# Nearest tap of the query and key convolutions: scaled by ScalarE, added by GpSimd, with the folds moved on TensorE

**Trace summary.** How to read it: one execution, slowest core, us unless ns; L and a number is a source line. 1 busy time by engine, 2 the same in 40 slices (tenths; PEclk the granted TensorE clock), 3 DMA queues, 4 the chain that set the end, 5 groups by cost and what they waited for, 6 DMA issues and landing times. The chain is left out here.

```text
span 382.5 us, 7819 instructions; the slowest of 8 cores (377.5 to 382.5 us)
## 1 busy us (share of the span) xinstructions
PE 321.3 (84%) x2994; PEld 204.8 (54%) x2994; DVE 253.6 (66%) x622; ACT 184.1 (48%) x361; POOL 188.6 (49%) x274
## 2 busy tenths in 40 slices
PE   2999898998999997999997789887897678399555
PEld 1334673444564554646775656665766564278422
DVE  0655117495756679560379999999979798046875
ACT  1446665464777795353046444454254532134042
POOL 6587997587994766731206122234825000267401
PEclk9998898898999999999999699999999999769966
DMA  7999900070000000500004981110130003100000
GB/s 172 260 317 297 239 0 1 20 216 0 0 2 0 0 4 4 215 0 2 0 4 109 288 306 32 31 36 25 30 84 2 1 29 56 27 4 3 1 2 27
DMA packets 21582, 27.20 MB, mean 71 GB/s; under 512 B 10152, under 2 KB 18600, under 8 KB 19880
## 3 DMA queue, kind: packets, MB, share of 16 engines
q1 hardware_dynamic: 21016, 26.63, 24.6%
q10 hardware_dynamic: 528, 0.07, 0.1%
HBM read 24.64 MB, written 2.03 MB: 70 GB/s over the span
## 5 line engine op out<-in xcount | busy, mean ns | idle before, releaser
L433 PE MATMUL xa_wide<-xa_wk,xa_ctxT 128*128 128x512 f32 x128 | 65.8, 644 | 7.4 <-DMA xa_wk<-in_L_xattn_Wk 7.4
L523 ACT ACTIVATE xa_sq<-xa_wide 128x1024 f32<-128x1024 f32 (+1 forms) x38 | 38.9, 1022 | 29.7 <-PE xa_wide L433 26.4
L718 POOL TENSOR_TENSOR xa_rk<-xa_rk,top_minus_half 128x16 f32<-128x16 f32 x16 | 47.1, 2946 | 1.3
L995 POOL TENSOR_TENSOR da_pairs<-da_prod 128x256 f32<-128x256 f32 x32 | 22.6, 727 | 44.3 <-DVE da_prod L1503 44.2
L568 DVE TENSOR_REDUCE xa_ssk<-xa_sq 128x8 f32<-128x1024 f32 x32 | 38.7, 1212 | 6.5 <-ACT xa_sq L523 6.4
L433 PEld LDWEIGHTS xa_wide<-xa_wk,xa_ctxT 128*128 128x128 f32 x128 | 23.8, 204 | 29.3 <-issue 27.5
L1180 PE MATMUL da_banks<-da_xnT,da_wvg 128*128 128x256 f32 x128 | 30.5, 385 | 8.1 <-ACT dw_wq L1433 6.1
L1481 DVE SCALAR_TENSOR_TENSOR da_kq<-da_banks,dw_taps,da_kq 128x248 f32<-128x248 f32 (+2 forms) x96 | 37.0, 455 | 0.3 <-ACT da_kq L1376 0.3
L1140 POOL TENSOR_TENSOR da_pairs<-da_pairs,dw_wq 128x512 f32<-128x512 f32 x8 | 10.1, 1268 | 44.8 <-ACT da_pairs L1441 44.8
L1180 PEld LDWEIGHTS da_banks<-da_xnT,da_wvg 128*128 128x128 f32 x128 | 23.3, 190 | 13.1 <-ACT dw_wq L1433 5.8
L600 DVE CUSTOM_DVE_ANT_0 xa_ssb<-xa_scores,xa_rkb 128x257 f32<-128x257 f32 x32 | 13.6, 424 | 24.7 <-issue 18.6
(11 more groups left out here) (274 smaller groups left out, 689.6 us busy)
## 6 DMA issues: line engine op xcount, KB each, us to landing
dw_wk<-in_L_xattn_Wq SPq DMA_DIRECT2D x1, 2048.0 KB, 14.7
xa_wo<-in_L_xattn_Wo SPq DMA_DIRECT2D x1, 2048.0 KB, 22.7
dw_wq<-in_L_attn_Wq SPq DMA_DIRECT2D x1, 2048.0 KB, 11.2
dw_wk<-in_L_attn_Wk SPq DMA_DIRECT2D x1, 2048.0 KB, 8.7
da_wo<-in_L_attn_Wo SPq DMA_DIRECT2D x1, 2048.0 KB, 12.5
da_wvg<-in_L_attn_Wv SPq DMA_DIRECT2D x1, 2048.0 KB, 19.4
da_wvg<-in_L_attn_Wg SPq DMA_DIRECT2D x1, 2048.0 KB, 20.8
dw_wk<-in_L_ffn_w_T SPq DMA_DIRECT2D x2, 704.0 KB, 7.8
```

What stands on the lines that cost most here:

```text
L433: mm = pe.matmul(out, ctxT[:, use[1], i * P:(i + 1) * P], wk[:, cols], start=True, stop=True)
L523: act.activation(sq[0:rows, n % 2, :], values, ACT.Square).then_inc(s_sq, 1)
L718: pool.tensor_tensor(rk[:, at, :], rk[:, at, :], minus_half[:, 0:H], ALU.pow).then_inc(s_rk, 1)
L995: pool.tensor_tensor(pairs[:, k % 2, q, :], prod[:, q % 2, 0, :], prod[:, q % 2, 1, :], ALU.add).then_inc(s_half, 1)
```

**Old kernel.**

| | us |
|---|---|
| median of 3 runs (range) | 391.21 (383.2 to 391.25) |
| profiled execution | 384.27 |
| its span on the slowest core | 382.5 (8 cores: 377.5 to 382.5) |
| PE, PEld, DVE, ACT, POOL busy over the span | 321.3, 204.8, 253.6, 184.1, 188.6 |
| mean granted clock of TensorE, by core | 0.934 to 0.945 |

**Computes.**

```python
x = x + cross_attention(layernorm(x), ctx)            # x is (64, 32, 256)
x = x + delta_attention(layernorm(x))                 # the part that the change touches
x = x + ternary_feed_forward(layernorm(x))

def _short_conv(x, w):                                # K = 4 taps, causal, one filter for each channel
    xp = pad(x, K - 1 zeros ahead in time)
    return silu(depthwise_conv(xp, w))                # y[t] = w3 x[t] + w2 x[t-1] + w1 x[t-2] + w0 x[t-3]

q = _short_conv(hidden @ Wq, conv_q)                  # 16 heads of 128 channels; k and v likewise
k = _short_conv(hidden @ Wk, conv_k)
q = q * rsqrt(sum(q * q)) * SCALE ; k = k * rsqrt(sum(k * k))
S = S * exp(g_t); delta = beta_t (v_t - k_t S); S = S + k_t delta; o_t = q_t S      # 32 steps in time
y = rmsnorm(o * silu(gate)) @ Wo
```

**Patch.** From the second pair on, ScalarE writes the tap one step back, scaled, from the bank to a new buffer `shifted`; VectorE adds the two taps further back (4 operations for each of query and key in place of 6), and GpSimd adds `shifted` to `kq`, one step in time later, in one operation for queries and one for keys. SiLU now waits for GpSimd, and the ScalarE work on the next pair's query bank stands ahead of it. The projection of the queries stands ahead of the folds on TensorE's queue. The first pair is worked as before. The bank is released as before by the last tap of VectorE.

```diff
@@ -876,6 +876,7 @@
     PROJ, ABC, GRAM, GSUM, OUT, YS = 0, 2, 3, 5, 6, 7
     SSQ = 256
     TAPS = 6
+    FAR = 4
     SLOTS = 4
     WARM = 26
 
@@ -903,6 +904,7 @@
     kq = m.sb("kq", [P, SLOTS, BB, 2, T])
     kx = m.sb("kx", [P, 2, BB, 2, T])
     qsq = m.sb("qsq", [P, 2, TB])
+    shifted = m.sb("shifted", [P, 2, BB, T])
     E = m.sb("E", [P, 2, 4, 2, P])
     prod = m.sb("prod", [P, 2, 2, TB // 2])
     pairs = m.sb("pairs", [P, 2, 4, TB // 2])
@@ -942,6 +944,7 @@
     s_pv, s_pg, s_tap3v, s_tapv, s_vs, s_vT, s_v, s_sg = (
         m.sem(n) for n in ("pv", "pg", "tap3v", "tapv", "vs", "vT", "v", "sg"))
     s_raw = m.sem("raw")
+    s_copy, s_near = m.sem("copy"), m.sem("near")
     s_o, s_z, s_zsq, s_ssz, s_den, s_rs, s_y, s_acc, s_iq = (
         m.sem(n) for n in ("o", "z", "zsq", "ssz", "den", "rs", "y", "acc", "iq"))
 
@@ -977,6 +980,14 @@
 
         return (GRAM, OUT)[q % 2] + f
 
+    def tapped(k, j):
+
+        return TAPS * (j + 1) if k == 0 else 2 * TAPS + FAR * (2 * (k - 1) + j + 1)
+
+    def copied(k, j):
+
+        return 2 * (2 * (k - 1) + j + 1)
+
     def pair_bank(k, j):
 
         return OUT + j if k == 1 else PROJ + j
@@ -994,6 +1005,13 @@
         pool.wait_ge(s_prod, 4 * k + q + 1)
         pool.tensor_tensor(pairs[:, k % 2, q, :], prod[:, q % 2, 0, :], prod[:, q % 2, 1, :], ALU.add).then_inc(s_half, 1)
 
+
+    def add_near(pool, k, j):
+
+        pool.wait_ge(s_tap, tapped(k, j))
+        pool.wait_ge(s_copy, copied(k, j))
+        buf = kq[:, k % SLOTS, :, 1 - j, 1:T]
+        pool.tensor_tensor(buf, buf, shifted[:, j, :, 0:T - 1], ALU.add).then_inc(s_near, 1)
 
     def y_bank(k, q):
 
@@ -1119,8 +1137,12 @@
             assert n == DECAY_STEPS + PART_STEPS
             pool.memset(bd[:, :, :], 0.0).then_inc(s_cleared, 1)
             pool.wait_ge(early.s_small, early.SMALLS)
+            add_near(pool, 1, 0)
+            add_near(pool, 1, 1)
             for k in range(K8):
                 for q in range(4):
+                    if q % 2 == 0 and k + 2 < K8:
+                        add_near(pool, k + 2, q // 2)
                     add_halves(pool, k, q)
                     if k >= K8 // 2 and q % 2:
                         pool.wait_ge(s_wo, 16)
@@ -1183,7 +1205,7 @@
 
             def project_qk(k, j):
                 if k > 1:
-                    pe.wait_ge(s_tap, TAPS * (2 * (k - 1 if k > 2 else 0) + j + 1))
+                    pe.wait_ge(s_tap, tapped(k - 1 if k > 2 else 0, j))
                 elif k == 0:
                     pe.wait_ge(early.s_w[j], 16)
                 project(pair_bank(k, j), wqk[j], k, s_pq)
@@ -1197,7 +1219,7 @@
                 if k or q > 1:
                     pe.wait_ge(s_prod, 4 * k + q - 1)
                 elif q == 1:
-                    pe.wait_ge(s_tap, TAPS * 4)
+                    pe.wait_ge(s_tap, tapped(1, 1))
                 for b in range(4):
                     for g2 in range(2):
                         for f in range(2):
@@ -1231,7 +1253,7 @@
                 if k == 0:
                     pe.wait_ge(s_wvg[0], 16)
                 if k < 2:
-                    pe.wait_ge(s_tap, TAPS * (2 * K8 - 1 + k))
+                    pe.wait_ge(s_tap, tapped(K8 - 1, k))
                 elif k < 4:
                     pe.wait_ge(s_prod, 4 * K8 - 1)
                     pe.wait_ge(s_iq, 1)
@@ -1283,10 +1305,10 @@
                 for k in now(LAG_SCAN):
                     if k:
                         spread_decays(k, 1)
+                for k in now(0):
+                    project_qk(k, 0)
                 for k in sums(s):
                     sum_halves(k)
-                for k in now(0):
-                    project_qk(k, 0)
                 for k in now(LAG_GRAM):
                     pe.wait_ge(s_qsq, k + 1)
                     pe.wait_ge(s_prod, 4 * k + 1)
@@ -1376,6 +1398,12 @@
                     act.activation(kq[:, k % SLOTS, B * h2:B * h2 + B, 1 - j, :],
                                    banks[:, pair_bank(k, j), two(h2)].rearrange("p (b t) -> p b t", t=T),
                                    ACT.Copy, scale=taps[:, 4 * j + 3, 2 * k + h2:2 * k + h2 + 1]).then_inc(s_tap3, 1)
+                if k:
+                    wait(act, s_near, 2 * (k - 2) + j + 1 if k > 1 else 0)
+                    for h2 in range(2):
+                        act.activation(shifted[:, j, B * h2:B * h2 + B, :],
+                                       banks[:, pair_bank(k, j), two(h2)].rearrange("p (b t) -> p b t", t=T),
+                                       ACT.Copy, scale=taps[:, 4 * j + 2, 2 * k + h2:2 * k + h2 + 1]).then_inc(s_copy, 1)
 
 
             last_taps(0, 0)
@@ -1396,11 +1424,14 @@
                     gram_out(k)
                 for k in now(LAG_TAP):
                     own_kq = kq[:, k % SLOTS, :, :, :]
-                    for j in range(2):
-                        act.wait_ge(s_tap, TAPS * (2 * k + j + 1))
-                        act.activation(own_kq[:, :, 1 - j, :], own_kq[:, :, 1 - j, :], ACT.Silu).then_inc(s_kq, 1)
                     if 0 < k < K8 - 1:
                         last_taps(k + 1, 0)
+                    for j in range(2):
+                        if k == 0:
+                            act.wait_ge(s_tap, tapped(k, j))
+                        else:
+                            act.wait_ge(s_near, 2 * (k - 1) + j + 1)
+                        act.activation(own_kq[:, :, 1 - j, :], own_kq[:, :, 1 - j, :], ACT.Silu).then_inc(s_kq, 1)
                     if k > 1:
                         act.wait_ge(s_gram, 4 * (k - 1))
                         act.wait_ge(s_ssq, k - 1)
@@ -1467,14 +1498,14 @@
                                           op0=ALU.max, op1=ALU.add))
             assert n == DECAY_STEPS
 
-            def add_taps(buf, bank, row, k, ready, first, count, between=iter(())):
+            def add_taps(buf, bank, row, k, ready, first, count, between=iter(()), nearest=1):
 
                 src = banks[:, bank, :].rearrange("p (b t) -> p b t", t=T)
-                for d in range(1, 4):
+                for d in range(nearest, 4):
                     for h2 in range(2):
-                        at = 2 * (d - 1) + h2
+                        at = 2 * (d - nearest) + h2
                         bs = slice(B * h2, B * h2 + B)
-                        if d == 1:
+                        if d == nearest:
                             dve.wait_ge(first[0], first[1] + 1)
                         else:
                             dve.wait_ge(ready, count + at - 1)
@@ -1532,7 +1563,9 @@
                     if k > 1:
                         scan_decays(k, 0)
                 for k in now(LAG_TAP):
-                    add_taps(kq[:, k % SLOTS, :, 1, :], pair_bank(k, 0), 0, k, s_tap, (s_tap3, 4 * k + 1), TAPS * 2 * k)
+                    add_taps(kq[:, k % SLOTS, :, 1, :], pair_bank(k, 0), 0, k, s_tap,
+                             (s_copy, copied(k, 0) - 1) if k else (s_tap3, 1),
+                             tapped(k - 1, 1) if k else 0, nearest=2 if k else 1)
                 if LAG_SCAN <= s <= LAG_SCAN + 1:
                     scan_decays(s - LAG_SCAN, 0)
                 for k in now(LAG_GRAM):
@@ -1542,7 +1575,9 @@
                     if k:
                         scan_decays(k, 1)
                 for k in now(LAG_TAP):
-                    add_taps(kq[:, k % SLOTS, :, 0, :], pair_bank(k, 1), 4, k, s_tap, (s_tap3, 4 * k + 3), TAPS * (2 * k + 1))
+                    add_taps(kq[:, k % SLOTS, :, 0, :], pair_bank(k, 1), 4, k, s_tap,
+                             (s_copy, copied(k, 1) - 1) if k else (s_tap3, 3),
+                             tapped(k, 0), nearest=2 if k else 1)
                     if k == K8 - 1:
                         dve.wait_ge(s_beta, 16)
                         dve.tensor_scalar(beta[:, :], beta[:, :], 1.0, None, ALU.add).then_inc(s_sig, 1)
```

**After the run.** The edit saved 1.6% of the run time.

| | before | changed |
|---|---|---|
| median of 4 runs | 387.20 us | 378.31 us |
| range | 382.92 to 391.25 | 376.45 to 386.67 |
| profiled execution | 384.27 | 378.86 |
| spans of the 8 cores in it | 377.5 to 382.5 | 369.8 to 377.1 |

The ratio of changed to before is 0.9837, with a 95% interval of 0.9802 to 0.9873: faster, by 1.3 to 2.0%. (The ratio leaves out executions in which one die ran at a lower clock; the medians do not.)

The account below looks back on a forecast made before the run. VectorE was taken to bound the stage, with TensorE next; seven pairs at 0.9 us, 6.3 us less about half a microsecond, gave close to 6 us off 383.2 and 384.27 us: 378 us, range 373 to 386 us.

Parts of the forecast that it names:

- VectorE bounds the stage, the ceiling is 1.54 us a pair, 10.8 us in all: VectorE, busy 72.15 of the stage's 75 us, loses four taps a pair: at most 1.54 us a pair, 10.8 over seven.
- What is added lands on engines with room, and the later SiLU does not reach the chain: Per pair, ScalarE copies (1.9 us at most) and two GpSimd adds (about 1.4 us each) fit; later SiLU delays nothing.
- TensorE is next, so a pair shrinks by less than 1.54 us: In mid-stage TensorE's own work, about 8.3 us a pair, exceeds VectorE's remaining 7.7 us and limits the gain.
- The size: 0.9 us a pair, from two waits of TensorE, 0.63 and 0.29 us: TensorE waits for VectorE 0.92 us in a 9.24 us mid-stage pair, so each full step shrinks by 0.9 us.
- Seven pairs at 0.9 us, little lost on the way, all of it arriving at the end: Over the stage, 6.3 us less about half a microsecond of mutual waits, close to 6 us, reaches the kernel's end.
- The other side: each GpSimd add in the chain, 392 us: 14 GpSimd adds with SiLU behind cost 19.6 us against 10.8 saved, about 392 us; slower by over 2% had chance 0.11.

**Why the prediction came out right, and which of its terms were off.**

The prediction was 378 us, 6 us under the kernel before; measured were 378.31 us and a ratio of 0.9837 (0.9802 to 0.9873). The cause of the gain is the relief of VectorE: it was busy for 18.43 of 18.5 us over two pairs, four of its twelve tap operations per pair went away, and a pair of heads fell from 9.25 to 8.01 us. The gain stops there because TensorE is as full. The mechanism was right; that the total came so near is in part luck, as two terms were off in opposite directions.

**VectorE bounds the stage, the ceiling is 1.54 us a pair, 10.8 us in all.** Right. The busy time of VectorE's query and key taps fell from 37.0 to 26.2 us.

**What is added lands on engines with room, and the later SiLU does not reach the chain.** Right. The GpSimd add took 1.25 us (1.4 were estimated from an add half as wide, 727 ns). With the nearest tap left out, and so without these copies and adds, a pair still took 8.01 us, and the cores at full clock had a median span of 374.0 us against 372.8.

**TensorE is next, so a pair shrinks by less than 1.54 us.** Right, and shown from both sides. Taking 1.54 us more off VectorE, by leaving out the farthest tap too, brought 0.35 us a pair, halving TensorE's projections alone brought 0.30, and both together 1.60.

**The size: 0.9 us a pair, from two waits of TensorE, 0.63 and 0.29 us.** This term was too small: the pair shrank by 1.24 us, and TensorE's floor is not 8.3 us but 7.7 (measured with the farthest tap left out too). Two things were missing from it. First, the wait of 0.63 us stands in the first pair after the late steps on the slowest core; from the next pair on it is 0.78 us there, as on every core. In the kernel before, core 4:

```profile
243.93 1.99 PE L1180 MATMUL da_banks<-da_xnT,dw_wk 128*128 128x256 f32 x8 [0.78 <-DVE da_kq L1481]
...
248.62 1.99 PE L1180 MATMUL da_banks<-da_xnT,dw_wq 128*128 128x256 f32 x8 [0.29 <-DVE da_kq L1481]
```

So TensorE waited 0.78 + 0.29 = 1.07 us a pair, not 0.92. Second, the listed idle time understates what a wait costs. In the changed kernel the key projection starts 0.17 us before the modelled end of the matmuls ahead and takes 1.95 us; before, it came after a wait and took 1.99. So a wait costs 0.2 us beyond what is listed; at two waits a pair, as an estimate, that is 0.4 us. Together they put TensorE's own work at 9.24 - 1.07 - 0.4 = 7.8 us, near the 7.66 measured. The pair does not reach that floor, as VectorE's own of 7.7 us lies beside it and the two wait for each other in turn. Over two pairs the same matmuls show 16.35 us busy before and 15.72 after. The Trainium skill, in "Perfetto Trace Analysis", section "Summary: the profiler window per engine type", says that the end of a TensorE instruction in a profile is an estimate; these two figures for one and the same work agree with that.

**Seven pairs at 0.9 us, little lost on the way, all of it arriving at the end.** This was off too, in the other direction. From VectorE's first scan of the decays of one pair to that of the next is a step, and there are seven; on core 4, where TensorE never stopped in them, they gained 8.3 us. Averaged over the eight cores of the two profiled executions they gained 6.21 us, as in step 3 and partly in step 4 the changed kernel lost time. Another 0.77 us were gained ahead of the first scan, where the second pair's query taps are worked. After the last of these scans 0.96 us were lost again, which no experiment explains. And 1.04 us come from the stretch ahead of the first tap, which the change does not touch: that part is scatter between executions. Together this is the mean span's fall by 7.06 us, from 379.88 to 372.82. The time is that of the slowest core, and the slowest fell by 5.4 us only (382.5 to 377.1), 1.9 of them in the stretch that the change does not touch.

What was lost in steps 3 and 4 is this: TensorE stood still for 1.95 us, waiting for nothing that the profile shows, while 6 MB of later weights were being loaded; its granted clock then fell to a mean of 0.66 over 5 us, and the two steps took 19.46 us on that core and 16.21 on the undisturbed one. In the kernel before the stops were there as well, up to 1.46 us, but those two steps took at most 19.09 us on any core and 18.49 on the best, a spread of 0.6 us; VectorE was the bound there and had work to cover them. With the weights loaded early the stops were gone from all cores, and steps 3 to 6 took 8.00 to 8.02 us on each, though that kernel took 383.17 us, as its first step grew from 5.2 to between 8.0 and 10.9 us. The Trainium skill, "Runtime: NRT & Kernel Launch", section "Instruction fetch mechanics", says that an engine's instructions come in blocks through a DMA queue of its own, at a cost mostly hidden. That the stops are such fetches, and not hidden while the DMA engines are full, is inferred from their going away with the loads: the page of the profile counts 24 packets on a queue called instruction (q8), but no row ties one of them to a stop.

**The folds.** The prediction gave the moved folds no term, and at full clock they have nearly none: with their old place on TensorE's queue restored a pair took 7.89 us, not 8.01. The gain is not theirs.

**The other side: each GpSimd add in the chain, 392 us.** It did not happen. GpSimd stood idle for 16.4 us in all until VectorE's taps were done, ScalarE's SiLU waited 5.2 us in all for GpSimd's adds, and no wait of VectorE or TensorE for them shows.

What stays open: why the clock falls after the stop on cores 2, 3 and 7 and not on core 1, whose stop of 2.18 us was the longest; where the 0.96 us after the last scan go; and how the changed kernel itself does at the lower clock, where only its variants were traced. In one of its executions two cores had a mean clock of 0.876, and both had a span of 384.9 us.

**What to carry to other kernels.**

When one engine is full and is relieved, find the floor of the next one. Read its waits in a pair that repeats unchanged from one to the next, not in the first after a disturbance (here 1.07 us a pair, not 0.92). And of TensorE, idle time behind another engine costs more than is listed, because in the records back-to-back groups overlap: the gain of a pair was 1.24 us, and TensorE's floor lay 1.58 us below the old pair. Two engines with floors next to each other are recognised by a square of four runs, each relieved alone and both together (8.01, 7.66, 7.71 and 6.41 us). Once the covering engine is no longer full, small stalls that were free before reach the end of the kernel: look at the slowest core, not at the median one.

**What the runs showed of the hardware.**

- A third level of the granted clock, held flat. On many cores of the experiments TensorE's granted clock read 0.81 through the stage, and in every half microsecond where that was looked at (15 us of one core). That is the level of neither 2.4 nor 1.2 GHz; eight projection matmuls took 2.34 us there, not 1.95. The Trainium skill, "TensorE: Matmul & The Clock Gate", Part 1, says that beside half and full rate a peak-current limit can hold the clock at 13/16 of full speed (81.2%), on the whole die. The level agrees with the 0.81 read here. The whole die does not: in the run without the nearest tap cores 2 and 3 read 0.81 and cores 0 and 1 of the same die 1.00, and the measurement decides. A pair then took 9.00 us where it took 8.01 at clock 1.00, and the kernel without the nearest tap had a median span of 381.2 us on cores with a mean clock near 0.88, against 383.9 for the kernel before: the gain from relieving VectorE shrinks from some 6 us to 3, as TensorE's floor rises to 9.00 us, towards the 9.24 that a pair took at clock 1.00 with VectorE as the bound.
- TensorE can stand still between matmuls that wait for nothing, for 0.3 to 2.2 us on seven cores of the changed kernel, while the last 6 MB of weights are loaded or as those loads end (the DMA share was 1.00 ahead of the stop on core 2, and 0.26 to 0.68 in the one on core 0); the four kernels with less work in the stage than the changed one (the nearest tap, or taps and projections, left out) showed stops up to 3.15 us, and with the loads out of the way there was none in those steps.
- GpSimd's two-input add of 128x496 in place took 1.25 us with VectorE at work all the time, and VectorE's products kept their 681 ns (678 before): no slowdown of either by the other can be seen.
